# Third pass of a graph network on one core: messages one step later, and eight slots of gathered rows

## The chip, the cores and the metric

The kernel runs on one core of one Trainium2 chip. The metric is the device time of one execution in microseconds (us), as the median of several runs. The times of the engines come from one execution that the hardware profiler recorded: PE is the matrix engine (TensorE; PEld its weight loads), DVE the vector engine, ACT the scalar engine, POOL the GpSimd engine, SP the SyncE queue that issues transfers.

## The reference

There are 12,500 nodes with 32 features and 200,000 edges, sorted by destination. Two layers follow each other, each ending in a residual and a layer norm. The first sums the features of the sources of each node's edges, twice. The second is the one of the third pass:

```python
feat_src = (feat @ W2s + b2s).reshape(n, H, F)        # H = 2, F = 32
feat_dst = (feat @ W2d + b2d).reshape(n, H, F)
en = feat_src[src]
ev = feat_dst[dst]
e = leaky_relu(en + ev, 0.2)
e = sum(e * attn, axis=-1, keepdims=True)
m = segment_max(e, dst)
ee = exp(e - m[dst])
alpha = ee / maximum(segment_sum(ee, dst)[dst], 1e-09)
msg = softmax(en * r_feat * alpha, axis=-1)           # r_feat: the attributes of the edge
g_agg = segment_sum(msg, dst)
rst = (feat + sum(g_agg, axis=1)) @ W1 + b1
```

## The kernel before

Two passes gather the features of the sources and sum them (the first half of the time). Then a short stage makes the tables `fs_scratch` and `fd_scratch` in DRAM (rows of 64 projected features and 2 linear score terms), and the third pass computes the attention scores, their softmax over each destination, and the messages.

The third pass walks over 196 steps of 1,024 edges (8 tiles of 128; two groups `g` of four tiles `k`). `SLOTS` is 4. All engines run the same list of steps, each in its own order, and meet by semaphores. In step `m`, beside each other:

- POOL gathers the source rows of step `m` into slot `m % 4` of `gath`, eight indirect transfers (L1948). It first waits until PE has used the slot (`spread`, of step m-4) and until SP's store of it has landed (`en_stored`); both waits stand in the record of L1945.
- SP loads two windows of `fd_scratch` (L1890). It then loads, for the message step `n = m - 32`, the stored rows (L1902) and the attributes of the edges (two transfers, L1907), after waiting for the message matmuls (`summed`) that used the same row buffer last. Then it waits for the gathers of step `m`, stores them to `en_scratch` (L1912), and loads the places of a later step (L1875).
- PE copies the gathered rows into PSUM through an identity matmul (L1984, four instructions), adds the destination rows with one-hot matmuls (L1990, sixteen), and then sums messages into 128 destinations with sixteen matmuls (L2010).
- DVE multiplies the rows of message step `n = m - 33` by their attributes (L2129), makes the one-hot of step m+1 (L2097), takes the maximum of the rows (L2136 to L2143), waits for PE's spread (the wait is recorded at L2150; the first instruction behind it is L2154), computes the score (L2154, L2157, L2163), and then works on message step `n - 1`: a one-hot for every second step (L2170), sums (L2178), the addition of PE's sums to the table of nodes (L2188), the reciprocal (L2192) and the product (L2196) that PE's messages take.
- ACT makes the one-hot of the other steps (L2053, L2056) and the exponentials of step `n` (L2073).

Messages lag 33 steps behind the scores (`LAG`), because a softmax part covers 28 steps (`PART` 7 iterations of 4). After each such part, in four steps in a row, DVE runs one piece of the softmax each (scans over up to 28 steps of scores, with small transposes on PE between). There are six of these in the loop, the first in steps 28 to 31. Behind step 195 the tail does the messages of the last 33 steps without scores; there POOL takes part in the products (L1963 to L1971).

The rows of a message step live in one of four buffers `en` (attributes in `r`), and in the tail also in `gath` (attributes in `oht`), which are free by then. `home(n)` says where.

Ahead of the change PE takes message `n - 2` in its step, DVE and ACT make the one-hot of `n - 1`, and DVE adds the sums of `n - 3` to the table.

Of the kernel before, what the change touches and what calls it, by code (L numbers as in the profile page):

```python
# [245 lines left out]
def build(nc, x, src, dst, edge_attr, wl_in, bl_in, wr_in, wl_out, bl_out, wr_out,  # L246
# [22 lines left out]
    with ExitStack() as whole:  # L269
        def sb(name, shape, dt=F32, ctx=whole):  # L270
# [4 lines left out]
                   for stage in ("sum_x", "sum_y", "scores")}  # L275
# [1418 lines left out]
        LAG = (PART + 1) * SLOTS + 1  # L1694
        TAIL = NS - LAG
        DEEP = -(-TAIL // SLOTS) * SLOTS
        assert PART * IG + BEFORE <= SROWS and IT > PART + 3
        with ExitStack() as ctx:
# [14 lines left out]
            en, at = take(at, SLOTS, ST, ROW)  # L1713
            r, at = take(at, SLOTS, ST, HID)
# [12 lines left out]
            fdw = sb("fdw", [WINDOW, SLOTS, SG, ROW], F32, ctx)  # L1727
            top = sb("top", [P, ST * H], F32, ctx)
# [20 lines left out]
            gathered = by_slot["scores"]  # L1749
            fd_loaded = [sem(f"fd_loaded{s}") for s in range(SLOTS)]  # L1750
            en_stored = [sem(f"en_stored{s}") for s in range(SLOTS)]
# [10 lines left out]
            loaded = [sem(f"loaded{s}") for s in range(2 * SLOTS)]  # L1762
# [18 lines left out]
            def tail(engine, before, step, lag=LAG):  # L1781
# [30 lines left out]
            def home(n):  # L1812

                return n % SLOTS if n < DEEP else (n - DEEP + SLOTS) % (2 * SLOTS)

            def rows_of(n):

                q = home(n)
                return en[:, q, :, :] if q < SLOTS else gath[:, q - SLOTS, :, :]

            def attributes_of(n):

                q = home(n)
                return r[:, q, :, :] if q < SLOTS else oht[:, (q - SLOTS) // 2, (q - SLOTS) % 2 * K:, :]\
# [22 lines left out]
            def rows_in(m, s):  # L1847

                return slot_count(m, s, 16 * ST) - (16 * PADS if isinstance(m, int) and m == NS - 1 else 0)
# [8 lines left out]
            def _(sp):  # L1858
# [25 lines left out]
                def step(m, n, s, piece):  # L1884
# [7 lines left out]
                    if exists(n, 0):  # L1892
                        q, stored_in = home(n), n % SLOTS
                        if last_in(q, n) is not None:
                            sp.wait_ge(summed, last_in(q, n) + 1)
                        elif q >= SLOTS:
                            sp.wait_ge(en_stored[q - SLOTS], IT * 16)
                            for g in range(SG):
                                sp.wait_ge(spread[g], NS)
                        sp.wait_ge(en_stored[stored_in], slot_count(n, stored_in, 16))  # L1900
# [9 lines left out]
                    if m is not None:  # L1910
                        sp.wait_ge(gathered[s], rows_in(m, s))
                        sp.dma_start(en_dram[bass.ds(m, 1), :, :].rearrange("a p f -> (a p) f"),  # L1912
                                     gath[:, s, :, :].rearrange("p t f -> p (t f)")).then_inc(en_stored[s], 16)
# [7 lines left out]
                def softmax(part, piece):  # L1921
# [5 lines left out]
                    if piece == 3 and (part + 1) * PART >= IT:  # L1927
                        for s in range(SLOTS):
                            sp.wait_ge(en_stored[s], IT * 16)
# [9 lines left out]
            def _(pool):  # L1939
                for m in range(NS):  # L1940
                    s = m % SLOTS
                    if m >= SLOTS:
                        pool.wait_ge(spread[SG - 1], m - SLOTS + 1)
                        pool.wait_ge(en_stored[s], m // SLOTS * 16)
                    pool.sem_inc(opened, 1)  # L1945
                    for t in range(real_tiles(m)):
                        g, k = m * SG + t // K, t % K
                        pool.indirect_dma_start(  # L1948
                            out=gath[:, s, t, :], out_offset=None, in_=fs_dram,
# [26 lines left out]
            def _(pe):  # L1976
                def step(m, n, s, piece):
                    if m is not None:
                        pe.wait_ge(gathered[s], rows_in(m, s))
                        for g in range(SG):  # L1980
# [3 lines left out]
                            pe.matmul(ps_e[s % 2][g][:, :, 0:ROW], ident[:, :], gath[:, s, g * K:(g + 1) * K, :],  # L1984
# [10 lines left out]
                    if exists(n, 2):  # L1995
                        q = (s - 2 - (0 if m is None else LAG)) % SLOTS
                        par = q % 2
                        if scaled_on_vector(n - 2):
                            pe.wait_ge(msg_vector, scaled_by_vector(n - 2))
                        else:  # L2000
                            pe.wait_ge(msg_ready, n - 1 - scaled_by_vector(n - 2))
                        if onehot_on_vector(n - 2):
                            pe.wait_ge(oh_msg_vector, onehots_by_vector(n - 2))
# [454 lines left out]
```

## Time and profile before

| | us |
|---|---|
| median of 3 runs (5391.86 to 5403.1) | 5401.15 |
| the profiled execution | 5384.96 |
| its span, first to last instruction | 5383.2 |
| third pass in it | about 2682 to 5354 |
| gathers of the third pass | 2682.7 to 5150 |

The page of the profile gives, for 40 equal slices of the span (134.6 us each), the busy share of each engine in tenths. For each group of instructions it gives their busy time, the mean of one, and the idle time of the engine ahead of them with what ended it ("releaser"). "issue" there is idle time in which the engine waited for nothing that the profile shows; "remote" is an event whose origin it can't name. A row of windows gives a stretch and its length in us, then for PE, PEld, DVE, ACT and POOL in this order the busy us and the number of instructions, then PE's granted clock, the share of the DMA engines and GB/s. A row of the time order gives start, us, engine, line and what it does, and in brackets the idle time of the engine ahead of it.

### The profile page before, as it was taken

The numbers are of one execution on the slowest core, as the hardware profiler recorded it, in microseconds if no ns is written. First come the engines' busy times: TensorE is split into PE (matmuls) and PEld (weight loads), VectorE is DVE, ScalarE is ACT, GpSimd is POOL, SyncE is SP. The second block draws the span as 40 slices with busy tenths as digits, with TensorE's granted clock in tenths as the row PEclk, the third lists the DMA queues.
The fourth block names the chain that finished last, engine by engine and source line by source line (L and its number), as shares of the span: only waits on it lengthen the run. The fifth ranks groups of instructions, "written<-read, shape, count | busy, mean of one in ns | idle before, by whom it ended". The sixth has DMA issues, their size and how long they took to land. (4 is left out here: it accounts for less than half of the span.)

```text
span 5383.2 us, 78228 instructions
## 1 busy us (share of the span) xinstructions
PE 3446.9 (64%) x26045; PEld 2492.4 (46%) x26045; DVE 2396.6 (45%) x6875; ACT 2704.5 (50%) x7068; POOL 2947.4 (55%) x2955
## 2 busy tenths in 40 slices
PE   5877887777767777677744355465564654655556
PEld 3444444444444444444534345454454554544544
DVE  8755544333411111111512345644655556446477
ACT  5665655555533333333300056566565665665666
POOL 4654554444344444444366666566566665665646
PEclk9888888888877777777855566666666766676667
DMA  3443443333455555555433334444444443444432
GB/s 97 157 156 143 165 159 134 140 143 145 154 173 169 178 168 179 171 172 171 143 78 77 81 95 118 103 116 107 107 119 102 117 115 97 115 115 106 114 110 83
DMA packets 347732, 698.51 MB, mean 130 GB/s; under 512 B 125563, under 2 KB 207541, under 8 KB 339418
## 3 DMA queue, kind: packets, MB, share of 16 engines
q1 hardware_dynamic: 257168, 620.81, 33.4%
q0 software_dynamic: 88192, 72.56, 9.3%
q8 instruction: 213, 3.49, 0.3%
q14 instruction: 190, 1.55, 0.1%
q10 hardware_dynamic: 1969, 0.10, 0.0%
HBM read 437.19 MB, written 255.99 MB: 129 GB/s over the span
## 5 line engine op out<-in xcount | busy, mean ns | idle before, releaser
L1948 POOL DMA_INDIRECT gath<-fs_scratch,src_idx x1564 | 1554.4, 994 | 921.5 <-issue 464.1
L2073 ACT ACTIVATE scratch<-scratch,bias,weight 128x32 f32<-128x32 f32 x2608 | 951.0, 402 | 468.4 <-issue 400.0
L896 ACT ACTIVATE scratch<-sum_x_ps_c 128x600 bf16<-128x600 f32 (+7 forms) x1003 | 774.6, 827 | 535.0 <-PE sum_x_ps_c L933 375.5
L833 POOL DMA_INDIRECT gath<-in_x,src_idx x620 | 661.4, 1067 | 653.7 <-PE sum_x_ps_s L986 459.3
L833 POOL DMA_INDIRECT gath<-y_scratch,src_idx x540 | 521.7, 966 | 601.7 <-PE sum_y_ps_s L986 425.8
L1990 PE MATMUL ps_e<-fdw,scratch 128*128 128x66 f32 x3136 | 547.8, 339 | 289.1 <-issue 240.3
L1990 PEld LDWEIGHTS ps_e<-fdw,scratch 128*128 128x128 f32 x3136 | 549.6, 259 | 363.4 <-issue 292.1
L2154 DVE SCALAR_TENSOR_TENSOR scratch<-ps_e,attn_sb 128x128 f32<-128x128 f32 x784 | 187.7, 282 | 1156.3 <-remote 1087.5
L2010 PE MATMUL ps_m<-scratch 128*64 128x128 f32 x2880 | 536.8, 356 | 232.7 <-issue 117.7
L933 PE MATMUL sum_x_ps_c<-e_tab,scratch 128*128 128x300 bf16 (+7 forms) x2006 | 531.1, 354 | 204.6 <-ACT scratch L896 119.7
L2010 PEld LDWEIGHTS ps_m<-scratch 128*64 128x64 f32 x2880 | 462.8, 185 | 262.2 <-issue 143.3
L1984 PE MATMUL ps_e<-gath,ident 128*128 128x264 f32 x784 | 338.4, 538 | 377.5 <-issue 258.3
L1008 DVE TENSOR_SCALAR e_tab<-scratch 128x1300 bf16<-128x1300 f16 (+13 forms) x1024 | 446.5, 447 | 294.6 <-PE sum_x_ps_c L933 188.6
L896 ACT ACTIVATE scratch<-sum_y_ps_c 128x750 bf16<-128x750 f32 (+1 forms) x224 | 177.3, 797 | 715.8 <-remote 367.1
L962 PE MATMUL sum_x_ps_d<-parts,scratch 128*128 128x96 bf16 x5800 | 443.4, 220 | 98.9 <-ACT scratch L896 53.1
L962 PEld LDWEIGHTS sum_x_ps_d<-parts,scratch 128*128 128x128 bf16 x5800 | 381.7, 107 | 247.0 <-ACT scratch L896 80.9
L1984 PEld LDWEIGHTS ps_e<-gath,ident 128*128 128x128 f32 x784 | 184.3, 257 | 461.7 <-issue 340.9
L962 PE MATMUL sum_y_ps_d<-parts,scratch 128*128 128x96 bf16 x3600 | 267.6, 228 | 157.9 <-issue 143.2
L962 PE MATMUL sum_y_ps_c<-parts,scratch 128*128 128x96 bf16 x3600 | 268.5, 230 | 137.5 <-issue 136.1
L2053 ACT ACTIVATE scratch<-iota,dst_rel 128x128 f32<-128x128 f32 x848 | 258.2, 387 | 161.8 <-PE ps_m L2010 75.4
L1045 DVE TENSOR_SCALAR scratch<-iota,head_rel 120x128 f32<-120x128 f32 (+5 forms) x130 | 39.3, 302 | 661.1 <-remote 275.0
L2073 ACT ACTIVATION_READ_ACCUMULATOR scratch<-scratch,bias,weight 128x1 f32 x1304 | 247.3, 190 | 153.6 <-issue 152.7
(306 smaller groups left out, 4726.3 us busy)
## 6 DMA issues: line engine op xcount, KB each, us to landing
count_scratch<-scratch SPq DMA_DIRECT2D x58, 3200.0 KB
scratch<-count_scratch SPq DMA_DIRECT2D x232, 800.0 KB
en_scratch<-gath SPq DMA_DIRECT2D x196, 264.0 KB
onehot<-rel_scratch SPq DMA_DIRECT2D x196, 256.0 KB
scratch<-in_edge_attr_2x SPq DMA_DIRECT2D x390, 128.0 KB, 2.8
scratch<-en_scratch SPq DMA_DIRECT2D x180, 264.0 KB
gath<-fs_scratch,src_idx POOLq DMA_INDIRECT x1564
fdw<-fd_scratch SPq DMA_DIRECT2D x392, 33.0 KB
```

The source lines that it names most:

```text
L833: pool.indirect_dma_start(out=gath[:, s, t, 0:F], out_offset=None, in_=table_dram, in_offset=bass.IndirectOffsetOnAxis(ap=src_idx[:, g, k: ...
L896: act.activation(to, ps_c[u % pairs][:, :, 0:q].rearrange("p h (d a) -> p h a d", d=d), ACT.Copy).then_inc(kept, 1)
L933: m = pe.matmul(ps_c[u % pairs][:, h, 0:q], lows[:, item % RING, i, :], cells[:, item % RING, at:at + q], start=True, stop=True)
L962: m = pe.matmul(product_of(j), counts[:, plan.buffer(b), a, :], parts[:, a, :], start=(a == 0), stop=(a == NK - 1))
L1008: d = dve.tensor_scalar(cells[:, n % RING, i * width:(i + 1) * width], count_up[:, 0:width], head_key[:, tile:tile + 1], None, ALU.is_equal)
L1948: pool.indirect_dma_start(out=gath[:, s, t, :], out_offset=None, in_=fs_dram, in_offset=bass.IndirectOffsetOnAxis(ap=src_idx[:, g, k:k + 1 ...
L1984: pe.matmul(ps_e[s % 2][g][:, :, 0:ROW], ident[:, :], gath[:, s, g * K:(g + 1) * K, :], start=True, stop=False)
L1990: t = pe.matmul(ps_e[s % 2][g][:, k, 0:ROW], oht[:, s % 2, g * K + k, :], fdw[:, s, g, :], start=False, stop=(k == K - 1))
L2010: t = pe.matmul(ps_m[par][:, g * WINDOW:(g + 1) * WINDOW], rows_of(n - 2)[:, g * K + k, 0:HID], oh_msg[:, par, g * K + k, :], start=(k == ...
L2053: far = act.activation(to[:, t, :], iota[:, :], ACT.Square, bias=places[:, t:t + 1], scale=-1.0)
L2073: e = act.activation(rows, rows, ACT.Exp, bias=bias[:, q, i:i + 1], scale=weight[:, q, i:i + 1], accum_out=total[:, q, i:i + 1] if i < K * ...
L2154: dve.scalar_tensor_tensor(parts[:, :, h, 0:F], ps_e[s % 2][g][:, :, h * F:(h + 1) * F], 0.0, wide(attn_sb[:, h * F:(h + 1) * F], 1, [P, K ...
```

## The change

PE takes message `n - 3` in its step, the one-hot is made for `n - 2`, and the sums of `n - 4` are added to the table; the exponentials, sums, reciprocal and product stay where they are. So that the rows live one step longer, there are five buffers `en` and `r` in place of four (`HELD`), and the list of steps is one longer (NS + 4). Beside it the gathered rows get eight slots in place of four: `gath` and a new tensor `gath_more` of the same size, with eight semaphores each for gathered and stored. POOL's gathers of step `m` so wait for the spread and the store of step m-8. `SLOTS` stays 4 for all else, the windows `fdw` and the places among it.

```diff
         LAG = (PART + 1) * SLOTS + 1
+        GATHERED = 2 * SLOTS
         TAIL = NS - LAG
-        DEEP = -(-TAIL // SLOTS) * SLOTS
+        DEEP = TAIL + 1
+        HELD = SLOTS + 1
...
-            en, at = take(at, SLOTS, ST, ROW)
-            r, at = take(at, SLOTS, ST, HID)
+            en, at = take(at, HELD, ST, ROW)
+            r, at = take(at, HELD, ST, HID)
...
+            gath_more = sb("gath_more", [P, SLOTS, ST, ROW], F32, ctx)
...
-                for n in range(n, NS + 3):
+                for n in range(n, NS + 4):
...
             def home(n):
 
-                return n % SLOTS if n < DEEP else (n - DEEP + SLOTS) % (2 * SLOTS)
+                if n < DEEP:
+                    return n % HELD
+                i = (n - DEEP) % (HELD + SLOTS)
+                return HELD + i if i < SLOTS else (DEEP + i - SLOTS) % HELD
+
+            def gathered_in(m):
+
+                s = m % GATHERED
+                return gath[:, s, :, :] if s < SLOTS else gath_more[:, s - SLOTS, :, :]
...
                     if m is not None:
-                        sp.wait_ge(gathered[s], rows_in(m, s))
+                        sp.wait_ge(gathered[m % GATHERED], rows_in(m))
...
                 for m in range(NS):
-                    s = m % SLOTS
-                    if m >= SLOTS:
-                        pool.wait_ge(spread[SG - 1], m - SLOTS + 1)
-                        pool.wait_ge(en_stored[s], m // SLOTS * 16)
+                    s = m % GATHERED
+                    if m >= GATHERED:
+                        pool.wait_ge(spread[SG - 1], m - GATHERED + 1)
+                        pool.wait_ge(en_stored[s], (uses(m) - 1) * 16)
...
                         else:
-                            pe.wait_ge(oh_msg_ready, n - 1 - onehots_by_vector(n - 2))
-                        if after(n, 4):
-                            pe.wait_ge(added, (n - 3) * SG)
+                            pe.wait_ge(oh_msg_ready, n - 2 - onehots_by_vector(n - 3))
+                        if after(n, 5):
+                            pe.wait_ge(added, (n - 4) * SG)
                         for g in range(SG):
                             for k in range(K):
                                 t = pe.matmul(ps_m[par][:, g * WINDOW:(g + 1) * WINDOW],
-                                              rows_of(n - 2)[:, g * K + k, 0:HID], oh_msg[:, par, g * K + k, :],
+                                              rows_of(n - 3)[:, g * K + k, 0:HID], oh_msg[:, par, g * K + k, :],
                                               start=(k == 0), stop=(k == K - 1))
...
                 def step(m, n, s, piece):
-                    if exists(n, 1) and not onehot_on_vector(n - 1):
-                        if after(n, 3):
-                            act.wait_ge(summed, n - 2)
-                        make_onehot(oh_msg[:, (s - 1 - (0 if m is None else LAG)) % SLOTS % 2, :, :], n - 1)
+                    if exists(n, 2) and not onehot_on_vector(n - 2):
+                        if after(n, 4):
+                            act.wait_ge(summed, n - 3)
+                        make_onehot(oh_msg[:, n % 2, :, :], n - 2)
...
-                    if exists(n, 3):
-                        dve.wait_ge(summed, n - 2)
+                    if exists(n, 4):
+                        dve.wait_ge(summed, n - 3)
```

## Rows read from the trace of the kernel before

**Rows 1.** The page's 40 slices: busy tenths of POOL.

```profile
POOL 4654554444344444444366666566566665665646
```

**Rows 2.** Windows of the three stretches: before messages, with them, behind the last gather.

```profile
2682.00:3113.00 431.00, 187.69 (x710) 161.24 (x710) 117.79 (x337) 4.01 (x13) 284.61 (x292) 0.52 0.36 81
3113.00:5170.00 2057.00, 1175.71 (x5890) 1006.62 (x5890) 1118.34 (x3105) 1284.21 (x4613) 1269.83 (x1273) 0.67 0.44 110
5170.00:5354.00 184.00, 96.25 (x587) 85.77 (x585) 154.63 (x298) 113.13 (x284) 114.50 (x91) 0.76 0.31 92
```

**Rows 3.** Waits with messages: us in total, times, longest.

```profile
DVE scratch L2154 <- remote: 829.0, 88, 15.0
...
PE ps_m L2010 <- DVE scratch L2196: 77.3, 45, 3.1
...
POOL gath L1948 <- DMA en_scratch<-gath: 163.1, 43, 9.3
```

**Rows 4.** One period in time order, POOL: start, us, instruction, idle before.

```profile
3569.90 0.94 POOL L1948 DMA_INDIRECT gath<-fs_scratch,src_idx  x1 [3.73 <-remote]
...
3579.43 0.94 POOL L1948 DMA_INDIRECT gath<-fs_scratch,src_idx  x1 [0.30 <-issue]
...
3589.49 0.95 POOL L1948 DMA_INDIRECT gath<-fs_scratch,src_idx  x1 [0.30 <-issue]
3594.19 0.94 POOL L1948 DMA_INDIRECT gath<-fs_scratch,src_idx  x1 [3.75 <-remote]
```

**Rows 5.** The same period: DVE, PE (two stretches) and SP's queue.

```profile
3593.36 0.49 DVE L2154 SCALAR_TENSOR_TENSOR scratch<-ps_e,attn_sb 128x128 f32<-128x128 f32 x2 [11.67 <-remote]
...
3594.50 0.70 DVE L2163 TENSOR_REDUCE e_tab<-scratch 128x16 f32<-128x528 f32 x1
...
3601.27 0.70 DVE L2163 TENSOR_REDUCE e_tab<-scratch 128x16 f32<-128x528 f32 x1
...
3578.86 1.90 PE L1990 MATMUL ps_e<-fdw,scratch 128*128 128x66 f32 x16
...
3601.81 1.16 PE L1984 MATMUL ps_e<-gath,ident 128*128 128x264 f32 x4
...
3579.35 0.43 SPq L1912 DMA_DIRECT2D en_scratch<-gath  x1
```

**Rows 6.** Windows of the two halves of that period.

```profile
3569.90:3581.70 11.80, 11.80 (x64) 10.91 (x63) 11.26 (x31) 11.08 (x40) 9.36 (x9) 0.66 0.62 169
3581.70:3593.30 11.60, 3.24 (x13) 1.96 (x12) 0.00 (x0) 4.32 (x17) 6.60 (x7) 0.63 0.29 70
```

**Rows 7.** POOL's wait for its next group, L1945.

```profile
L1945 POOLq EVENT_SEMAPHORE  x2: 43/304/565, 3574.4 to 3593.4; - x2
```

**Rows 8.** Window of four steps, 700 us later.

```profile
4263.00:4311.20 48.20, 28.34 (x148) 24.70 (x148) 24.07 (x71) 33.26 (x118) 31.82 (x32) 0.71 0.45 117
```

**Rows 9.** Windows before the messages: full speed, standstill, one whole period.

```profile
2740.20:2752.00 11.80, 9.57 (x40) 8.25 (x40) 7.14 (x24) 0.00 (x0) 9.06 (x10) 0.64 0.17 29
2752.00:2785.80 33.80, 12.10 (x42) 10.17 (x42) 2.38 (x9) 0.00 (x0) 21.61 (x23) 0.50 0.41 94
2740.20:2786.60 46.40, 21.87 (x83) 18.63 (x84) 10.21 (x35) 0.00 (x0) 30.71 (x33) 0.54 0.34 76
```

**Rows 10.** Window of a step with a piece of the softmax.

```profile
3796.30:3814.40 18.10, 8.36 (x40) 6.91 (x40) 15.73 (x37) 8.48 (x31) 10.18 (x9) 0.60 0.32 78
```

**Rows 11.** POOL's waits over four such steps.

```profile
POOL gath L1948 <- DMA en_scratch<-gath: 24.4, 4, 8.2
```

**Rows 12.** Steps 28 to 31, the first softmax: POOL's wait, and the window.

```profile
POOL gath L1948 <- PE ps_e L1990: 7.6, 2, 5.1
...
3064.00:3108.10 44.10, 20.30 (x75) 17.11 (x76) 30.80 (x68) 0.63 (x1) 27.08 (x25) 0.50 0.48 117
```

**Rows 13.** Windows of the last steps with scores.

```profile
5102.00:5150.00 48.00, 29.16 (x150) 25.04 (x149) 24.09 (x70) 33.76 (x124) 30.38 (x31) 0.66 0.46 117
5150.00:5170.00 20.00, 15.81 (x94) 14.56 (x95) 17.48 (x50) 17.72 (x67) 0.19 (x1) 0.74 0.50 143
```

More of the change, by code:

```diff
@@ L274, in build @@
         by_slot = {stage: [whole.enter_context(nc.semaphore(f"{stage}_gathered{s}")) for s in range(SLOTS)]
-                   for stage in ("sum_x", "sum_y", "scores")}
+                   for stage in ("sum_x", "sum_y")}
+        scores_gathered = [whole.enter_context(nc.semaphore(f"scores_gathered{s}")) for s in range(2 * SLOTS)]
         alone = {stage: whole.enter_context(nc.semaphore(f"{stage}_gathered"))
@@ L1746, in sem @@
                 return new_sem(ctx, f"e_{n}")
-            gathered = by_slot["scores"]
+            gathered = scores_gathered
             fd_loaded = [sem(f"fd_loaded{s}") for s in range(SLOTS)]
-            en_stored = [sem(f"en_stored{s}") for s in range(SLOTS)]
+            en_stored = [sem(f"en_stored{s}") for s in range(GATHERED)]
             onehot_ready, opened = sem("onehot_ready"), sem("opened")
@@ L1760, in build @@
                     "cin_turned", "shifted", "exped", "a_ready", "a_turned", "a_copied", "s_set", "e_staged"))
-            loaded = [sem(f"loaded{s}") for s in range(2 * SLOTS)]
+            loaded = [sem(f"loaded{s}") for s in range(HELD + SLOTS)]
             (multiplied, top_ready, bias_ready, exp_done, sum_ready, rec_ready, msg_ready, oh_msg_ready, summed,
@@ L1845, in after, with rows_in @@
                 return not isinstance(n, int) or n >= least
-            def rows_in(m, s):
-                return slot_count(m, s, 16 * ST) - (16 * PADS if isinstance(m, int) and m == NS - 1 else 0)
+            def rows_in(m):
+                return uses(m) * 16 * ST - (16 * PADS if m == NS - 1 else 0)
             def slot_count(m, s, per):
@@ L1927, in softmax @@
                     if piece == 3 and (part + 1) * PART >= IT:
+                        for s in range(GATHERED):
+                            sp.wait_ge(en_stored[s], all_uses(s) * 16)
                         for s in range(SLOTS):
-                            sp.wait_ge(en_stored[s], IT * 16)
                             sp.wait_ge(rel_loaded[s], (NS + SLOTS - 1 - s) // SLOTS * 16)
@@ L1948, in _ @@
                         pool.indirect_dma_start(
-                            out=gath[:, s, t, :], out_offset=None, in_=fs_dram,
+                            out=gathered_in(m)[:, t, :], out_offset=None, in_=fs_dram,
                             in_offset=bass.IndirectOffsetOnAxis(ap=src_idx[:, g, k:k + 1], axis=0),
@@ L1978, in step @@
                     if m is not None:
-                        pe.wait_ge(gathered[s], rows_in(m, s))
+                        pe.wait_ge(gathered[m % GATHERED], rows_in(m))
                         for g in range(SG):
@@ L1982, in step @@
                                 pe.wait_ge(spread_used[g], m - 1)
[L1984 removed]
+                            pe.matmul(ps_e[s % 2][g][:, :, 0:ROW], ident[:, :],
+                                      gathered_in(m)[:, g * K:(g + 1) * K, :],
                                       start=True, stop=False)
@@ L2108, in before @@
                     if isinstance(n, int):
-                        if n + SLOTS - 1 < 3:
+                        if n + SLOTS - 1 < 4:
                             return
-                        if base[0] is not None and 0 <= (n - 3) * SG - base[0] < IG and isinstance(it, tuple):
+                        if base[0] is not None and 0 <= (n - 4) * SG - base[0] < IG and isinstance(it, tuple):
                             return
-                        n = min(max(n - 3, 0), NS - SLOTS)
+                        n = min(max(n - 4, 0), NS - SLOTS)
                         base[0] = n * SG
@@ L2117, in before @@
                         base[0] = None
-                        first = (n - 3) * SG
+                        first = (n - 4) * SG
                     starts[:] = nc.values_load_multi_w_load_instructions(
```

52 lines of the change are left out of this document (28 added, 24 removed).

## The prediction

> **What bounds the kernel now.** I read the page first: the third pass is its right half, from about 2682 us to 5354 us [rows 1], and no engine is busy for more than about 65% of it. The stretches by windows say the same [rows 2]: before the messages (steps 0 to 34) POOL is busy 285 of 431 us, with messages 1270 of 2057 us, all by the gathers. So I asked who waits. The list of waits [rows 3] has one entry far above the others: DVE ahead of L2154, "remote", 829 us in 88 waits of up to 15 us. PE's waits for DVE's finished messages (L2196) are 77 us, POOL's for a slot that is still being stored 163 us in 43 waits.
>
> Then one period in time order [rows 4 to 6]; the last group gives the busy times of its two halves. POOL issues two groups of eight gathers back to back, one each 1.25 us, 3569.9 to 3590.4. For 11.8 us everybody works: DVE is busy 11.3 of 11.8 us, PE and ACT over 90%. Then DVE stops at L2154 for 11.7 us, though the spread matmuls (L1990) it waits for ended by 3581; PE and ACT creep, 13 matmuls and 17 instructions in the time in which they had done 64 and 40; POOL gathers on at its own pace. 3 us after the run's last gather all start again at once. POOL itself passes its wait for the next group (L1945) only then, at 3593.4 [rows 7]. I call this the standstill. The period is 24.1 us for two steps, and it repeats: two of them, 700 us on, hold 32 gathers in 48.2 us [rows 8]. Two more cases give the rule. Before the messages a run has 32 gathers and the period is 46.3 us for four steps, of which again only the first 11.8 us are full speed [rows 9]. In the softmax steps DVE has some 9 us more work each, a slot comes free about each 18 us, POOL waits for it (24 us in four waits) and so runs in eights, and there is no standstill: DVE is busy 15.7 of 18.1 us [rows 10, 11]. So: a run of gathers longer than some nine (11 to 12 us) brings the others down until it has ended. What lies under it no row says; that it follows the length of the run, the rows do.
>
> So a steady step costs 12.05 us, by two bounds that meet: POOL's 16 gathers plus one pause of 3.7 us, and DVE's full-speed stretch, 11.8 us and a little, into which two of its steps (24.1 us of work in the four steps of rows 8, 6.0 us each) just go. PE is not short of gathered rows: the run's first group is through by 3580.4, and its identity matmuls (L1984) start at 3601.8 [rows 5], 21 us later.
>
> **The change, part by part.** *Eight slots of gathered rows.* POOL's group m waits for the spread and the store of step m-8, no longer m-4. The number of gathers, stores, loads and bytes is the same. In the steady stretch I put the gain at nothing: with more slots POOL first gets four groups further ahead, and from then on a slot again comes free only as a step is done, in the same order and at the same place of the period, only four steps later. What hides the edit is DVE's full-speed stretch: two steps go into it, so two slots come free for each run. If that cover is gone, the price is a rival below.
>
> The four extra groups have to be gathered somewhere, and that is a loss once. Before the messages the steps wait for the gathers, and POOL can't get ahead. At step 28 the softmax steps slow the others down; before, POOL was held back there by slots (7.6 us in two waits for PE's spread) and ran in eights, with DVE busy 31 of 44 us [rows 12]. With eight slots it runs on: one more run of 32 in place of them, 46.3 - 11.8 = 34.5 us of standstill. In such a stretch DVE is busy 7% and PE 36%, against 60 and 81% ahead of it [rows 9], so I count about a seventh as done anyway: +30 us.
>
> At the end it pays: POOL is done four steps earlier, so steps 188 to 191 run without a standstill. They take 48 us now, with DVE busy 24.1; after the last gather DVE is busy 17.5 of 20 us [rows 13]. 24.1 / 0.875 = 27.5 us: -20.5 us. At the start groups 4 to 7 have no slot to wait for, which joins two runs and takes away one pause: 46.3 less 32 x 1.25 = 6.3 us: -6 us.
>
> *Messages one step later.* Moved: 16 matmuls and the wait for them on PE, the one-hot of ACT or DVE (8 + 1 or 1 instructions), two additions of DVE; none is added but for one last step. ACT waits for the messages of the same PE step as before, SyncE's load of row n waits for message n-5 in place of n-4, which is again PE's last step, and its store and the places queued behind it move no further: that is what the fifth buffer pays for. What goes is PE's wait for DVE's L2196, 77 us. I cost it at nothing: it lies in full-speed stretches, where DVE has no idle time and sets the pace (its L2163 of the next step follows after 6.8 us, rows 5). Without that cover it would be worth up to -77 us [rows 3]. Behind PE's wait in its queue are the next step's identity matmuls; nobody waits for these then. In the tail PE does nothing but messages, each after POOL's or DVE's product, so the lag changes no order there: 0 to +5 us (a tail step is 184 / 36 = 5.1 us by rows 2), I take +1. Of the ninth buffer in the tail I expect nothing: no wait of the tail is for a load.
>
> The sum: -6 + 30 - 20.5 + 1 = +4.5 us on the profiled execution's 5385 us: 5389.5. The median of the runs is 16 us above that execution, so 5406 us against 5401.
>
> The Trainium skill speaks here too (Perfetto Trace Analysis, Identifying Performance Opportunities): a gap that repeats on the engine that should be saturated can mean too few buffers. By that POOL's 3.7 us in each period are slots, and twice as many take them away; that is the first rival. The trace is against it in one point: the rows gathered in a run lie ready 21 us before they are used, so the pause delays no matmul; it only sets where POOL's next run begins.
>
> **Rivals.** *A, faster: the others keep up with longer runs.* With slots to spare POOL runs 32 long all through, as before the messages: 46.3 / 4 = 11.57 us a step against 12.05, for 163 steps less 24 of softmax: -0.48 x 139 = -67 us; with no pause at all 8 x 1.25 = 10.0 us, -285 us. For it: PE and ACT do get some work done in a standstill. Against: DVE doesn't, and it needs four times 6 us out of 12.
>
> *B, slower: runs of 24 and 8 in turn.* The store that frees the slot of a third group is issued at 3579.35 [rows 5], and the standstill begins two us later: the third group misses its run by a few us only; with slots ahead it is met, and a run is 24 long, then one of eight that waits for its slot. 24 x 1.25 + 3.7 = 33.7 us, then 10 us and a wait of 6 to 8 us as in the softmax steps: 50 to 52 us for four steps in place of 48.2: +0.45 to +0.95 us on 139 steps, +62 to +132 us. It decides if the steps done per run stay two with the run 24 long. Against: POOL's wait in the short run need not be so long.
>
> *C, faster: PE's 77 us were on the path* in part, since PE's step opens the store that frees a slot: -40 to -77 us.
>
> *D, slower: the refill comes back* after each of the six softmax parts: 6 x 30 = +180 us. Against: POOL is at its limit of slots there, before and after.
>
> **How the numbers follow.** Mine 0.42, A 0.22, B 0.20, C 0.10, D 0.06. 0.2% is 11 us, about what this kernel's measurement can tell. Mine has its own range from nothing lost at step 28 (5376) to no gain at the end and the whole 34.5 us lost (5435), and splits 0.09 faster, 0.20 same, 0.13 slower. Faster: 0.22 + 0.10 + 0.09 = 0.41; same 0.20; slower 0.13 + 0.20 + 0.06 = 0.39. The range takes in A's and C's first prices (5334, 5324) and B's lower one (5463): 5322 to 5465.
>
> **What would show it.** Steady periods of 16 gathers and 24.1 us again, DVE's total ahead of L2154 near 830 us and more by some 30; PE's wait for L2196 gone; the group of a step gathered some 48 us earlier than now ahead of its matmuls; near 3064 us one run of 32 gathers with DVE idle in it; the last gather near 5110 us and eight quick steps after it. Runs of 24 or 32 in the middle would be A or B, by the length of the period; shorter periods with 16 gathers would be C. The prediction fails if the length of a run is not what brings the standstill on.

## The result, and the profile after

The changed kernel takes 5448.5 us as the median of 16 runs (5420.8 to 5500.7), the kernel before 5402.7 us (5391.5 to 5453.6): a ratio of 1.0081, with a 95% interval of 1.0051 to 1.0111. It is slower by 46 us. The profiled execution took 5480.3 us, so it is one of the long ones; its span is 5478.5 us. The profiled execution of before, 5385.0 us, is shorter than any of its 16 runs. So the stages below differ by more than the medians do.

The page's slice of POOL in the changed kernel, beside [rows 1]:

```profile
POOL 4655554444344444444466666556555666665625
```

The third pass cut into four stages, for the kernel before and then for the changed one. The cuts are the first gather of the pass, the scores of steps 39, 187 and 195 (ends of the last instruction of the score, L2163 before, L2185 after), and the end of the span. Columns as in [rows 2].

```profile
2682.70:3192.10 509.40, 229.05 (x896) 196.13 (x897) 150.09 (x431) 53.65 (x191) 333.77 (x342) 0.54 0.36 81
3192.10:5092.80 1900.70, 1083.50 (x5423) 927.02 (x5422) 1040.24 (x2881) 1176.59 (x4224) 1183.28 (x1185) 0.68 0.44 111
5092.80:5172.20 79.40, 51.83 (x288) 45.45 (x288) 47.42 (x140) 59.49 (x219) 37.36 (x39) 0.72 0.49 131
5172.20:5383.20 211.00, 115.17 (x656) 91.59 (x656) 163.85 (x317) 121.86 (x298) 121.14 (x98) 0.73 0.29 86
```

```profile
2688.90:3242.40 553.50, 211.73 (x873) 177.23 (x874) 148.32 (x428) 51.84 (x190) 362.08 (x373) 0.56 0.34 76
3242.40:5199.80 1957.40, 1107.12 (x5445) 928.86 (x5443) 1044.64 (x2882) 1156.19 (x4227) 1191.39 (x1189) 0.67 0.42 108
5199.80:5252.20 52.40, 42.00 (x267) 37.21 (x268) 47.13 (x140) 50.91 (x194) 3.60 (x3) 0.86 0.57 173
5252.20:5478.50 226.30, 116.71 (x681) 93.25 (x679) 159.46 (x319) 127.64 (x321) 122.39 (x98) 0.74 0.27 80
```

Call them A (to step 39), B (the middle), C (steps 188 to 195) and D (the tail). The change makes A 44 us longer, B 57, D 15, and C 27 us shorter: +89 us in these two executions, against +46 us between the medians; where the surplus lies no run shows. DVE's busy time in each stage is the same within 5 us; what grew is idle time.

Where A goes can be seen at its beginning: windows of the changed kernel's first run of gathers and of two later ones, to be held against [rows 9], and POOL's gathers around its end (columns as in [rows 4]).

```profile
2688.90:2789.30 100.40, 21.75 (x77) 18.49 (x77) 8.15 (x20) 0.56 (x1) 76.27 (x80) 0.52 0.33 71
2789.30:2836.00 46.70, 18.36 (x78) 14.97 (x78) 10.06 (x32) 0.00 (x0) 25.78 (x27) 0.57 0.32 71
2836.00:2882.50 46.50, 21.70 (x85) 19.02 (x85) 9.60 (x32) 0.00 (x0) 30.18 (x33) 0.54 0.33 75
```

```profile
2788.34 0.94 POOL L1969 DMA_INDIRECT gath<-fs_scratch,src_idx  x1 [0.30 <-issue]
2802.30 0.94 POOL L1969 DMA_INDIRECT gath<-fs_scratch,src_idx  x1 [13.01 <-DMA onehot<-in_src]
```

POOL begins the pass with 80 gathers in one run, 100 us, in which DVE is busy 8 us. After that the period is what it was, 46.5 us for four steps. By the end of step 27's score the changed kernel is 54 us behind (395.7 us into the pass against 341.7); steps 28 to 39 give back 10.

The waits with messages in the changed kernel (3113 to 5230 us, as its pass is longer), which answer to [rows 3]:

```profile
DVE scratch L2176 <- DMA scratch<-in_dst: 646.5, 65, 15.2
DVE scratch L2176 <- DMA onehot<-in_src: 141.1, 26, 12.8
DVE scratch L2151 <- issue: 48.0, 37, 1.8
...
PE ps_m L2032 <- issue: 271.6, 235, 2.5
PE ps_m L2032 <- DVE table_a L2210: 17.3, 14, 2.3
...
POOL gath L1969 <- DMA en_scratch<-gath: 155.7, 26, 10.3
POOL gath_more L1969 <- DMA en_scratch<-gath_more: 143.4, 23, 9.6
```

The view now names transfers that were long done (`in_dst`, `in_src`) where it said "remote" before; the place is the same, DVE ahead of its first score instruction, 788 us. PE's wait for L2196 is gone. POOL's wait for stores is nearly double with twice the slots, 299 us against 163.

### The profile page after: what moved, and what is told of

Read it like the earlier page. It is cut to its first block and busy times, and to the rows that moved or that the text cites. A ratio compares the mean times of both kernels' runs of the same rounds, so it can differ in the third digit from the quotient of the medians.

```text
span 5478.5 us, 78230 instructions
## 1 busy us (share of the span) xinstructions
PE 3437.5 (63%) x26045; PEld 2460.5 (45%) x26045; DVE 2397.4 (44%) x6875; ACT 2678.3 (49%) x7068; POOL 2952.7 (54%) x2955
## 5 line engine op out<-in xcount | busy, mean ns | idle before, releaser
L1969 POOL DMA_INDIRECT gath<-fs_scratch,src_idx x796 | 793.3, 997 | 498.2 <-issue 225.2
L1969 POOL DMA_INDIRECT gath_more<-fs_scratch,src_idx x768 | 763.8, 995 | 468.4 <-issue 228.9
L2032 PE MATMUL ps_m<-scratch 128*64 128x128 f32 x2880 | 560.2, 355 | 323.7 <-issue 271.6
L2012 PEld LDWEIGHTS ps_e<-fdw,scratch 128*128 128x128 f32 x3136 | 532.9, 251 | 473.9 <-issue 356.7
L934 PEld LDWEIGHTS sum_x_ps_c<-e_tab,scratch 128*128 128x128 bf16 x2006 | 129.5, 101 | 414.7 <-issue 256.5
L963 PEld LDWEIGHTS sum_y_ps_d<-parts,scratch 128*128 128x128 bf16 x3600 | 202.7, 110 | 234.0 <-issue 217.9
```

The lines of the kernel that those rows point to most:

```text
L934: m = pe.matmul(ps_c[u % pairs][:, h, 0:q], lows[:, item % RING, i, :], cells[:, item % RING, at:at + q], start=True, stop=True)
L963: m = pe.matmul(product_of(j), counts[:, plan.buffer(b), a, :], parts[:, a, :], start=(a == 0), stop=(a == NK - 1))
L1969: pool.indirect_dma_start(out=gathered_in(m)[:, t, :], out_offset=None, in_=fs_dram, in_offset=bass.IndirectOffsetOnAxis(ap=src_idx[:, g, ...
L2012: t = pe.matmul(ps_e[s % 2][g][:, k, 0:ROW], oht[:, s % 2, g * K + k, :], fdw[:, s, g, :], start=False, stop=(k == K - 1))
L2032: t = pe.matmul(ps_m[par][:, g * WINDOW:(g + 1) * WINDOW], rows_of(n - 3)[:, g * K + k, 0:HID], oh_msg[:, par, g * K + k, :], start=(k == ...
```

## The experiments

Most runs were made on chips where the kernel before takes about 5300 us, not 5403. There are three of these (numbers 14, 3 and 2, with medians of 5296.2, 5307.2 and 5304.6 us for before); they are called "the second chip" below, and "the first chip" stands for those where before takes 5403 us (number 4, and the one of the result, whose number isn't known). Before was traced on number 3 alone of the three; its third pass is 2652 us there in place of 2700.5. So every ratio is to the runs of before on the very chip, but stages are held against the one trace of before from a like chip. Each trace is one execution, which can be as far as 34 us from the median of its kernel (32 us above it in the changed kernel, 34, 31 and 25 with the fills of 1.0, 0.5 and 1.4 us). Where the table says nothing, it is the second. The lengths of the stages in each kernel's profiled execution, cut as above (us):

| kernel | A | B | C | D | runs shared with before: ratio (95%) |
|---|---|---|---|---|---|
| before, first chip | 509.4 | 1900.7 | 79.4 | 211.0 | |
| changed, first chip | 553.5 | 1957.4 | 52.4 | 226.3 | 1.0081 (1.0051 to 1.0111) |
| before, second chip | 500.4 | 1861.2 | 79.1 | 211.3 | |
| messages later, alone | 497.0 | 1904.9 | 72.9 | 221.6 | 1.0090 (1.0055 to 1.0124) |
| the same again | 498.2 | 1921.4 | 72.7 | 222.9 | 1.0068 (1.0036 to 1.0101) |
| messages later, turns put back | 498.8 | 1877.7 | 78.7 | 219.7 | 0.9993 (0.9976 to 1.0010) |
| eight slots alone | 548.1 | 1879.6 | 57.3 | 216.1 | 1.0053 (1.0029 to 1.0077) |
| changed, slots from step 28 | 538.9 | 1891.4 | 52.4 | 226.5 | 1.0124 (1.0087 to 1.0162) |
| before + 0.5 us fill, first chip | 505.8 | 1899.1 | 79.4 | 211.2 | 0.9949 (0.9912 to 0.9985) |
| before + 1.0 us fill | 504.1 | 1875.1 | 79.6 | 212.0 | 0.9960 (0.9931 to 0.9988) |
| before + 1.4 us fill | 474.2 | 1828.0 | 70.3 | 212.3 | 0.9796 (0.9756 to 0.9836) |
| before + 1.8 us fill, first chip | 482.9 | 1814.9 | 91.5 | 212.3 | 0.9814 (0.9784 to 0.9844) |
| changed + 1.8 us fill | 481.5 | 1811.7 | 91.8 | 222.3 | 0.9874 (0.9844 to 0.9904) |
| the same, turns put back | 483.1 | 1811.5 | 90.9 | 221.9 | 0.9885 (0.9853 to 0.9917) |

**Each half alone.** First the later messages with five row buffers, without the slots:

```diff
-        GATHERED = 2 * SLOTS
+        GATHERED = SLOTS
```

> The changed kernel with four slots of gathered rows again (GATHERED = SLOTS); the later messages and the five row buffers stay. Theory S, the slots carry the whole loss: the kernel is as fast as before within 0.2% (11 us), runs of 16 gathers and 24.1 us per two steps all through, first run 40 gathers. Theory L, the later messages take part: the tail behind step 195 is some 15 us longer as in the changed kernel (226 against 211 us), and some steady periods are 28 us in place of 24: +15 to +60 us. My prediction had 0 to +5 us for this part.

Measured: 5340.9 us against 5296.2, a ratio of 1.0090. Theory L holds: the half that I had costed at +1 us loses some 45 us by itself (48 by its ratio). Beside the trace of before on the second chip, D is 10 us longer and B 44 us. The second half is the kernel before with the slots (`gath_more`, the semaphores, POOL's two waits and the users of `gath` as in the diff of the change, and nothing of the messages):

> The kernel before with eight slots of gathered rows; messages and row buffers as before. Theory S: the time of the changed kernel, +46 us: the first run has 80 gathers and step 27 ends some 54 us later, part comes back at the end (-25 us), and runs of 24 with pauses of 8 us behind them stand in the middle. Theory L: only the first run and the end are there, +54 - 25 = about +29 us, the middle is as before with 24.1 us per two steps, and the tail is 211 us.

Measured: 5326.1 us, a ratio of 1.0053, by that +28 us. That is Theory L's figure: A is 48 us longer, C 22 us shorter. B was to be as before and is 18 us longer, with three runs of 24 gathers in it (none in before); D, which was to be 211 us, is 216. So both halves lose. Their sum (28 us and, with the repetition below, 36 to 48 us, by the ratios) is more than the 46 us that both together lost on the other chip. The changed kernel itself wasn't run on this one; the next kernel, which is nearly the changed one, loses 66 us by its ratio and 51 by the medians.

**The refill put off.** POOL waits until step 28 as with four slots:

```diff
-                    if m >= GATHERED:
-                        pool.wait_ge(spread[SG - 1], m - GATHERED + 1)
-                        pool.wait_ge(en_stored[s], (uses(m) - 1) * 16)
+                    ago = SLOTS if m < PART * SLOTS else GATHERED
+                    if m >= ago:
+                        pool.wait_ge(spread[SG - 1], m - ago + 1)
+                        pool.wait_ge(en_stored[(m - ago) % GATHERED], uses(m - ago) * 16)
```

> The changed kernel, but for the groups before step 28 POOL waits for the slot of four steps ago, as with four slots; from step 28 on for that of eight steps ago. If getting four groups ahead costs the same wherever it is done (40 us of gathers in which the others stand still), the time is that of the changed kernel and only the place moves: step 27 ends as before, steps 28 to 39 take 50 us more. If the softmax steps hide most of it, as POOL is short of slots there anyway, it is 20 to 50 us faster than the changed kernel. My prediction's own figure for a refill at step 28 is +30 us with -6 us at the start: 30 us under the changed kernel.

Measured: 5347.0 us, 1.0124. It is no faster than the changed kernel; A is 38 us above before in place of 44 to 48. The place isn't where I had expected it: step 27 ends 54 us later than before, and steps 28 to 39 take 15 us less. Group 28 is gathered while the steps from 24 on are still waiting, in one run of 72 gathers, so the refill falls ahead of the softmax steps, and it costs nearly the same there. Getting four groups ahead costs about 40 us in both places tried. Whether the softmax steps would hide it, as the forecast of +30 us supposed, this run doesn't show.

**A gap in the run of gathers.** The rule that I had read from [rows 4 to 11] can be tried: let POOL do something else behind every eight gathers. In the kernel before, W is 512, 1024, 1536 or 2048:

```diff
+            idle = sb("idle", [P, W], F32, ctx)
+            idled = sem("idled")
...
                         ).then_inc(gathered[s], 16)
+                    if m:
+                        pool.wait_ge(idled, m)
+                    pool.memset(idle[:, :], 0.0).then_inc(idled, 1)
```

512 columns:

> The kernel before with one short fill of 128x512 on POOL (about 0.5 us) behind each group of eight gathers, with a semaphore of its own. Theory R, the standstill follows the length of an unbroken run of gathers and any other instruction ends the run: no standstill is left, DVE's 829 us ahead of L2154 fall below 300, and a step takes 8 x 1.25 + 0.8 = about 11 us: 60 us or more faster. Theory Q, it follows how many gathers were issued within some time, so that a gap under 1 us changes nothing: runs stay 16 long with 24.1 us and 1 or 2 us more for two steps, 0 to +150 us.

2048 columns:

> The same with a fill of 128x2048 (about 2 us). Theory R: 10 + 2.3 = 12.3 us a step without standstills, about the time before, +20 to +60 us. Theory Q: if 2 us are enough of a gap the same; if not, the standstill stays and two steps take 24.1 + 4 us: about +300 us. If this one is free of standstills and the short one is not, a gap between 0.8 and 2.3 us is what ends a run.

Measured, on the first chip: 5369.7 us with the short fill (0.54 us; ratio 0.9949) and 5304.1 us with the long one (1.8 us; 0.9814), against 5402.6. The short one leaves the runs of 16 and the waits, 805 us "remote" ahead of L2159, as Theory Q has it; the time, 33 us under before, is what neither theory forecast. The long one beats its own forecast, which had it at +20 to +60 us, by far: it is 98 us under before. The waits with messages (3113 to 5170 us) of the kernel with the long fill:

```profile
POOL gath L1950 <- issue: 367.7, 1277, 0.3
...
DVE scratch L2159 <- issue: 362.3, 154, 6.9
DVE scratch L2159 <- remote: 173.4, 48, 6.5
DVE scratch L2159 <- PE ps_e L1995: 92.7, 54, 4.8
...
PE ps_e L1989 <- DMA gath<-fs_scratch,src_idx: 448.5, 121, 7.8
```

"Remote" ahead of DVE's score has gone from 829 to 173 us. The waits have not gone with it: "issue" has 362 us now, and PE's spread 93. What has gone are the long ones. Between steps 39 and 187 DVE is idle ahead of its score for 782 us in before and 562 with the long fill; waits of over 8 us have 649 us of that in before (56 of them) and none with the long fill. There are 43 of them with the fill of 0.5 us, 30 with 1.0 and 16 with 1.4. POOL has no wait for a store left; and PE now waits for gathered rows, 448 us. The window of six steps there:

```profile
3914.00:3987.70 73.70, 51.58 (x217) 46.66 (x216) 45.31 (x106) 45.27 (x174) 59.91 (x54) 0.62 0.44 115
```

That is 12.3 us a step in B, no less than the 12.05 us of a steady period before. So in the steady stretch the standstills cost nothing against this fill; the gain of B (86 us on this chip) is made elsewhere. On average a step of B costs 1900.7 / 148 = 12.8 us before and 1814.9 / 148 = 12.3 with the fill. By its place in a part of 28 steps, almost all of that lies in the first twelve: the four softmax steps take 67 us together in place of 65, the eight behind them 18 us less than before, the other sixteen 2 us less. POOL gathers on during the softmax steps, and with no standstill afterwards the steps catch up.

The fill has a price on DVE too. Its copy of the weights, in the kernel before and with the long fill (count, busy us, mean ns; B alone):

```profile
L2140 DVE COPY weight<-nodes 128x16 f32<-128x16 f32 x148 | 35.0, 236 | 0.0
```

```profile
L2145 DVE COPY weight<-nodes 128x16 f32<-128x16 f32 x148 | 105.8, 715 | 0.0
```

The 40 copies that meet a fill take 1.94 us on average, the others 0.26; the additions and products (TENSOR_TENSOR) keep their time. DVE's busy time in B grows from 1040 to 1180 us. A gap made without a fill was not tried, nor a fill behind every sixteen gathers: each fill also lowers the mean rate of the gathers, so these runs don't tell the length of the gap from the rate.

The other two lengths:

> The kernel before with a fill of 128x1024 on POOL (about 1 us, half of the long one) behind each eight gathers. If a gap of about 1.5 us is enough to end a run, there is no standstill, POOL's eight gathers and the gap are the bound at 10 + 1.4 = 11.4 us a step, and it is 0.8 x 150 = 120 us faster than the long pause, some 220 us faster than before. If it needs 2 us, standstills stay and it is as the short pause, 0 to 1% faster than before.

> The kernel before with a fill of 128x1536 (about 1.4 us; a gap of 1.7 us) behind each eight gathers. If a gap of 1.7 us ends a run, all runs are free of standstills, the step is 10 + 1.8 = 11.8 us against 12.2 with the long fill, and it is some 60 us faster than that one. If 2 us are needed, it is slower than the long fill, within 1% of the kernel before.

Measured: 5288.9 us with 1024 columns against 5307.2 (0.9960) and 5204.2 us with 1536 against 5304.6 (0.9796). One stretch of each on POOL, first 1024 columns (and DVE's score in it), then 1536:

```profile
3915.42 0.97 POOL L1956 MEMSET idle<- 128x1024 f32 x1
3916.56 0.95 POOL L1950 DMA_INDIRECT gath<-fs_scratch,src_idx  x1 [0.17 <-issue]
...
3926.25 0.96 POOL L1956 MEMSET idle<- 128x1024 f32 x1
3929.06 0.95 POOL L1950 DMA_INDIRECT gath<-fs_scratch,src_idx  x1 [1.85 <-remote]
...
3928.26 0.49 DVE L2159 SCALAR_TENSOR_TENSOR scratch<-ps_e,attn_sb 128x128 f32<-128x128 f32 x2 [11.83 <-remote]
```

```profile
3300.23 1.39 POOL L1956 MEMSET idle<- 128x1536 f32 x1
3301.78 0.95 POOL L1950 DMA_INDIRECT gath<-fs_scratch,src_idx  x1 [0.16 <-issue]
...
3370.63 0.95 POOL L1950 DMA_INDIRECT gath<-fs_scratch,src_idx  x1 [7.34 <-DMA en_scratch<-gath]
```

With a gap of 1.1 us (from 3915.42 to 3916.56) DVE stood still for 11.8 us in that very stretch: not enough. With 1.6 us (3300.23 to 3301.78) stretches at the pace of the fill, with no standstill, change with others in which POOL is held by its slots again; over the whole trace DVE still waits 603 us for "remote" ahead of its score, against 1008 us in before on the second chip and 173 us with the long fill. So neither forecast is borne out: not all runs are free of standstills, and yet the kernel is 2% faster than before. That it is 60 us faster than the long fill can't be told: 0.9796 and 0.9814 are from different chips and have overlapping intervals. Either beats both kernels, by about 2%.

**The changed kernel without the standstill**, and beside it before and the first half once more:

> The kernel before, unchanged, for its trace on the same chip as the runs beside it: 33 us to the first score, some 308 us to step 27, 168 to step 39, 1900 to step 187, 80 to step 195 and 211 us behind it, as in its first trace.

> The later messages and five buffers with four slots of gathered rows once more, now beside a trace of the kernel before from the same chip. If the loss of about 0.9% is the later messages' own, it shows again here: some 10 us of it behind step 195, nothing before step 28, and 30 to 40 us between steps 39 and 187, where the periods of 24 us are broken by runs of 24 gathers with 8 us of pause. If the first result was the chip's, the ratio is within 0.2% of 1.

The half repeats: 1.0068, 36 us, with B 60 us (30 to 40 were expected) and D 12 us above before in the traces. Before's own trace here has A 9 and B 39 us shorter than on the first chip, C and D the same. The fill in the changed kernel sits in a free part of `scratch`, and counts on `opened`:

```diff
+            idle, at = take(at, 2048)
...
+                    pool.wait_ge(opened, 2 * m + 1)
+                    pool.memset(idle, 0.0).then_inc(opened, 1)
```

> The changed kernel with the long fill (128x2048) behind each eight gathers. If the change loses only by the standstills (refill in one run of 80 gathers, order of messages in the standing time), then with them gone it is as fast as the kernel before with the same fill, 1.9% under before, within 10 us; if the later messages cost in the tail on their own, it stays some 10 to 15 us behind it.

Measured: 5248.9 us against 5307.2, 0.9874. The stages say more than the ratio: A, B and C are within 3.2 us of those of before with the same fill on the other chip, and D is 10 us longer. Before with this fill was not run on the second chip, so the comparison crosses chips; as far as it goes, without standstills neither the slots nor the later messages cost anything outside the tail. And the two chips, 48 us apart in the third pass of before, agree: 2601.6 us (before with the fill, first chip) and 2607.3 us (changed with the fill, second), 10 us of the latter in D. That suggests that the chips differ in what the standstill costs; each is one execution.

**Whose turn it is.** DVE and ACT share the one-hots of the messages: DVE makes those of even message steps, ACT the others. A message step is 33 behind its score step, and before the change DVE made the one-hot of `n - 1`, so its turn fell on even steps. Made one step later, it falls on odd ones. POOL gathers for two steps in a run, so each pair of steps now has the turns the other way round. I put it back:

```diff
-                return on_vector(n, 0) or (0 < n <= TAIL and n % 2 == 0)
+                return on_vector(n, 2) or (0 < n <= TAIL and n % 2 == 1)
```

> The later messages with four slots, and DVE's turns at the one-hot put back to the steps in which it had them before: every odd message step in place of every even one, and in the tail the one-hot of message n with n mod 3 = 2 in place of 0, so that it doesn't fall into the step in which DVE also makes the product. Theory P, the shift of the turns is what the later messages cost: the tail behind step 195 is 211 us again (222 without this), and steps 39 to 187 take about 1861 us as before on this chip (1905 and 1921 without this): within 0.3% of before. Theory W, the later messages themselves break the order around the standstill: only the tail gains its 11 us, the middle stays 40 us or more above before.

Measured: 5300.9 us against 5304.6, 0.9993 (0.9976 to 1.0010). The loss of the later messages is gone within what can be told. B is 1877.7 us, 27 to 44 under the kernel without this edit and still 16 above before's trace; D has gained only 2 us. Theory P holds for most of the middle and fails for the tail. What the edit moves is seen in the ends of the scores. Here is DVE's score (L2185) and its one-hot (L2192) in time order, first in the changed kernel, then with the later messages and the turns put back:

```profile
3619.28 0.70 DVE L2185 TENSOR_REDUCE e_tab<-scratch 128x16 f32<-128x528 f32 x1
3637.82 0.70 DVE L2185 TENSOR_REDUCE e_tab<-scratch 128x16 f32<-128x528 f32 x1
3638.44 1.22 DVE L2192 TENSOR_TENSOR scratch<-iota,dst_rel 128x1024 f32<-128x1024 f32 x1
3647.84 0.70 DVE L2185 TENSOR_REDUCE e_tab<-scratch 128x16 f32<-128x528 f32 x1
3665.99 0.70 DVE L2185 TENSOR_REDUCE e_tab<-scratch 128x16 f32<-128x528 f32 x1
3666.61 1.22 DVE L2192 TENSOR_TENSOR scratch<-iota,dst_rel 128x1024 f32<-128x1024 f32 x1
```

```profile
3618.87 0.70 DVE L2185 TENSOR_REDUCE e_tab<-scratch 128x16 f32<-128x528 f32 x1
3635.66 0.70 DVE L2185 TENSOR_REDUCE e_tab<-scratch 128x16 f32<-128x528 f32 x1
3636.28 1.22 DVE L2192 TENSOR_TENSOR scratch<-iota,dst_rel 128x1024 f32<-128x1024 f32 x1
3642.45 0.70 DVE L2185 TENSOR_REDUCE e_tab<-scratch 128x16 f32<-128x528 f32 x1
3659.23 0.70 DVE L2185 TENSOR_REDUCE e_tab<-scratch 128x16 f32<-128x528 f32 x1
3659.85 1.22 DVE L2192 TENSOR_TENSOR scratch<-iota,dst_rel 128x1024 f32<-128x1024 f32 x1
```

In both, the long gap (the standstill) stands ahead of a step with DVE's own one-hot. In the first kernel two steps take 28.2 us, 3637.82 to 3665.99, and the standstills end in steps 69 and 71, odd ones. In the second they take 23.6 us, and the steps are 80 and 82. Counted over the 105 steps between 42 and 187 that lie outside the softmax parts, gaps of over 14 us between two scores end in an even step 53 times and in an odd one never in both traces of before; 51 and 2 with the slots alone; 43 and 8 with the turns put back; but 11 and 40, 10 and 32 in the two traces of the later messages, and 16 and 36 in the changed kernel. These steps take 12.0 us on average in before on the second chip, 12.1 with the turns put back, 12.5 in both with the messages later alone, and 13.0 in the changed kernel. The loss comes in pairs that take mostly 28 to 31 us in place of 24. Of the 53 pairs there (an even step and the odd one behind it), 23 take over 25.5 us in the changed kernel, 16 and 18 with the messages later alone, 6 with the turns put back, 8 with the slots alone, 4 and none in the traces of before. That the turn decides in which step of a pair the standstill falls, and that the time goes with it, is shown.

Why the odd one is dearer was not tested, but two differences can be seen in the changed kernel. In the standstill that ends in step 69 SP's store waits too; it is issued at 3637.80, and POOL's next group waits 8.4 us in place of 3.7 for a slot that is still being stored. And PE waits 3.1 us for the windows of step 70, whose loads SP also issued late. SP's, POOL's and PE's rows:

```profile
3637.80 0.43 SPq L1932 DMA_DIRECT2D en_scratch<-gath_more  x1
...
3638.89 0.88 SPq L1910 DMA_DIRECT2D fdw<-fd_scratch  x2
...
3641.68 1.21 POOL L1969 DMA_INDIRECT gath_more<-fs_scratch,src_idx  x1 [8.38 <-DMA en_scratch<-gath_more]
...
3643.45 3.68 PE L2012 MATMUL ps_e<-fdw,scratch 128*128 128x66 f32 x16 [3.11 <-DMA fdw<-fd_scratch]
```

In before both go out ahead of the standstill, the store of [rows 5] at 3579.35 and the load of the next windows 1 us behind it, and neither wait is there. Only the store goes with the turns over a whole trace: in B POOL waits for stores 155 and 116 us in the two traces of before, 215 and 241 with the messages later alone, 165 with the turns put back, and 291 in the changed kernel. PE's waits for windows are 58 us in the repetition of the later messages and still 50 with the turns put back (3060 to 5120 us). So the late store is the likelier reason.

The changed kernel with the turns put back and no fill, which would say what is left of its 46 us, was not run.

The same turns in the changed kernel with the fill:

> The changed kernel with the long fill behind each eight gathers, and the same turns put back. Theory P and W agree: the tail goes from 222 to about 211 us, and as the middle has no standstills and waits for the gathers, nothing else moves: 10 us faster than without the turns, 1.4 to 1.6% faster than the kernel before on this chip.

Measured: 5246.9 us against 5304.6, 0.9885; D is 221.9 us, not 211, and the 10 us expected from it are missing. The turns aren't what the tail costs.

## Why the prediction was right or wrong

The time, 5448.5 us, lies in the range, and slower had 0.39. That is luck in the main: my own account ended at 5435 us (with the whole +5 of the tail in it), and only B's price carried the range further. The forecast itself, no change that can be told, was not what happened, and its sum of +4.5 us stands against +46 measured. By its own steps:

- **"A run of gathers longer than some nine brings the others down until it has ended"** was borne out, and the fills show it: with a long gap behind each eight no wait of over 8 us is left in the middle. What the rule lacked is the size of the gap: 1.1 us isn't one, 1.6 us is for stretches, 2.0 us (the fill of 1.8 and 0.2 of issue) is. What lies under the standstill stays open.
- **"The start -6, the refill at step 28 +30".** This is the first step that failed. I wrote that before the messages POOL can't get ahead, because the steps wait for the gathers. But eight slots are free at the start, and two more come free as the first steps use theirs: POOL runs 80 gathers at once (40 in before), in a standstill by the prediction's own rule, and the steps fall behind it. The refill isn't at step 28 but at step 0: 54 us are lost by step 27, and 10 come back from there to step 39 (54 and 6.5 with the slots alone). Measured for both terms: +44 us in the changed kernel, +48 with the slots alone, in place of +24. The working for step 28 had the right kind of price (34.5 us of standstill for four groups); the stretch in which it is paid and the share that is made up were wrong.
- **"Steady 0".** For the slots that is nearly right: runs of 16 and 24.0 to 24.2 us per two steps in most of the middle, with +18 us in one trace from three runs of 24. Rival B had its runs of 24, with pauses of 9 to 10 us behind them, but only six in the middle of the changed kernel, not one in two.
- **"The end -20.5"** was right: -22 with the slots alone, and -27 in the changed kernel, where the later messages bring 6 of their own.
- **"Messages one step later: I cost it at nothing".** This is the second step that failed, and the larger one. That PE's 77 us lay under DVE's work was right: they are gone and nothing came of it (PE's idle time ahead of the same instruction is now 272 us of "issue" against 116). What I left out is that DVE's and ACT's turns at the one-hot go by the number of the message step, and so move to the other step of each pair when the one-hot is made a step later. I had counted the instruction as moved, but not that it moves relative to POOL's pairs of groups. Nor does SP's store "move no further", as I wrote: POOL's waits for stores rise from 116 to 215 and 241 us. The half cost 44 and 60 us in the middle of two traces, 27 to 44 of it by the turns; with these put back the whole half costs nothing that can be told.
- **"The tail +1"** measured +10 to +12 with the messages later alone and +15 in the changed kernel. That is the third miss. With the later messages and the turns put back, the addition of message 163 ends 58.0 us behind the last score in place of 51.6, that of message 175 9 us later than before, and the last 8 us later (185.6 against 177.3). One step of the tail, 4 to 5 us, is in it by the edit itself, as each addition comes a step later, the last one included; what the rest is stays open. It isn't the turns.
- **Rival A** (more slots let POOL run longer and the others keep up) was wrong: the others did not keep up in the one run of 80. The Trainium skill (Perfetto Trace Analysis, Identifying Performance Opportunities) reads a repeated gap on the engine that should be saturated as a possible sign of too few buffers; with twice the slots the period before the messages stayed 46.5 us, pause and all, so here the measurement decides against it. **Rival C** got nothing. **Rival D** did not occur: the 40 steps in and behind the softmax parts between 42 and 187 took 550 us against 581.

## What to carry to other kernels

When a producer that runs alone slows all the others, more buffers for it are a loss where they first fill up and no gain after, until the producer is done that much earlier at the end (here 22 us back of 48); look for what ends its run, and put that in. And when work in a pipeline is moved by one step, list everything that is chosen by the number of the step (turns, parities, halves): it moves too, relative to all that stayed.

## What was not expected of the hardware

A gap of about 2 us in POOL's gathers, made by an instruction with no use, is worth 1.9% of the kernel by its ratio (98 us between the medians) though the fill takes 1.8 us of POOL's time 196 times, 357 us in all, and makes DVE's copies that it meets seven times as long (1.94 us against 0.26). A gap of 1.1 us is worth a fifth of that. And the same kernel before differs by 106 us in its median between two chips; of the 90 us between its two traces, 48 are in the third pass. With the gaps in, the third passes of the two chips are within 6 us of each other.
